# One adjacency load ahead of one x load, with new tables of steps and zero products, in an eight-layer graph and expert kernel

### What is the reference?

```python
x = x + _L0_gnn_ref(_layernorm(x, axis=-1), adj, nodemask, L0_gnn_W, L0_gnn_a)
x = x + _L0_ffn_ref(_layernorm(x, axis=-1), ...)      # Mamba2 block, 4 chunks of 128 rows
x = x + _L1_gnn_ref(...); x = x + _L1_ffn_ref(...)    # 8 experts, top 2
x = x + _L2_gnn_ref(...); x = x + _L2_ffn_ref(...)
x = x + _L3_gnn_ref(...); x = x + _L3_ffn_ref(...)

# the graph layer
Wh = jnp.einsum('bni,io->bno', h, W)
f1 = Wh @ a1
f2 = Wh @ a2
e = jax.nn.leaky_relu(f1[:, :, None] + f2[:, None, :], negative_slope=ALPHA)
scores = jnp.where(adj > 0, e, NEG_BIG)
attention = jax.nn.softmax(scores, axis=2)
h_prime = jnp.einsum('bij,bjo->bio', attention, Wh)
```

### What was edited?

SyncE issues the loads as x of graph 0, the three set-up weights, adjacency of graph 0, x of graph 1, adjacency of graph 1, where it issued both x ahead of both adjacencies. The bytes are the same. The order of steps on all four engines and the counts of zero products are replaced throughout. In layer 0, TensorE's list begins with the set-up and then the transpose of graph 0, where it began with that transpose, and VectorE takes graph 0's mask ahead of graph 1's statistics.

```diff
             for b in range(B):
                 sp.dma_start(env.X[:, b * N:(b + 1) * N]..., x_in[b]).then_inc(env.x_loaded[b], 16)
                 if b == 0:
                     load_gnn(sp, 0)
-            for b in range(B):
                 sp.dma_start(env.adj_in[:, b, :, :], adj[b]).then_inc(env.adj_loaded[b], 16)
             load_mamba(sp)
...
 FILL = {
-    "Z": [[8, 0], [10, 0], [9, 8], [0, 3]],
-    "XT": [[12, 4], [3, 0], [0, 1], [0, 10]],
-    "TRANS": [[[6, 0, 0, 2], [2, 2, 8, 4]], [[0, 3, 0, 2], [0, 3, 3, 2]], [[4, 2, 0, 0], [4, 3, 3, 2]], [[0, 0, 0, 0], [2, 3, 0, 0]]],
-    "experts XT": [[5, 0], [2, 0], [0, 0]],
-    "choice": [[4, 0], [6, 0], [1, 0]],
-    "state XT": [0, 1],
-    "conv": [1, 0],
-    "mix": [0, 0, 0, 1, 2, 2, 5, 1],
-    "gated": [0, 1, 0, 0, 0, 0, 1, 0],
+    "Z": [[0, 0], [8, 0], [7, 12], [0, 2]],
+    "XT": [[11, 9], [5, 0], [1, 1], [0, 7]],
+    "TRANS": [[[9, 3, 1, 1], [3, 8, 3, 3]], [[0, 5, 0, 2], [3, 0, 1, 4]], [[4, 7, 3, 2], [4, 2, 1, 1]], [[0, 1, 0, 0], [0, 0, 0, 0]]],
+    "experts XT": [[1, 4], [0, 0], [0, 0]],
+    "choice": [[4, 0], [4, 0], [6, 0]],
+    "state XT": [0, 0],
+    "conv": [1, 2],
+    "mix": [2, 0, 1, 1, 5, 1, 4, 0],
+    "gated": [0, 0, 2, 1, 1, 4, 3, 0],
 }
...
     "tensor": """
-        gnn 0 0 2, gnn set-up 0 0 0, gnn 0 0 4, gnn 0 1 2, gnn 0 0 7-8, gnn 0 1 4, gnn 0 0 9-10, gnn 0 1 7, gnn 0 0 11,
-        mamba set-up 0 0 1, gnn 0 1 8, gnn 0 0 12, gnn 0 1 9, gnn 0 0 13, gnn 0 1 10, gnn 0 0 14, gnn 0 1 11-13, mamba xT 0 0,
+        gnn set-up 0 0 0, gnn 0 0 2, gnn 0 0 4, gnn 0 1 2, gnn 0 0 7-8, gnn 0 1 4, gnn 0 0 9-10, gnn 0 1 7, gnn 0 0 11,
+        gnn 0 1 8-9, gnn 0 0 12-13, gnn 0 1 10, gnn 0 0 14, gnn 0 1 11, mamba set-up 0 0 1, gnn 0 1 12-13, mamba xT 0 0,
...
     "vector": """
-        gnn 0 0 0-1, gnn 0 1 0-1, gnn 0 0 2, gnn 0 0 6, gnn 0 1 2, gnn 0 0 7-9, gnn 0 1 6, gnn 0 0 10, gnn 0 1 7, gnn 0 0 11,
+        gnn 0 0 0-2, gnn 0 1 0, gnn 0 0 6, gnn 0 1 1-2, gnn 0 0 7-9, gnn 0 1 6, mamba set-up 0 0 0, gnn 0 0 10, gnn 0 1 7,
...
```

More of the change, by code:

```diff
@@ L1728 @@
     "tensor": """
-        gnn 0 0 2, gnn set-up 0 0 0, gnn 0 0 4, gnn 0 1 2, gnn 0 0 7-8, gnn 0 1 4, gnn 0 0 9-10, gnn 0 1 7, gnn 0 0 11,
-        mamba set-up 0 0 1, gnn 0 1 8, gnn 0 0 12, gnn 0 1 9, gnn 0 0 13, gnn 0 1 10, gnn 0 0 14, gnn 0 1 11-13, mamba xT 0 0,
-        gnn 0 1 14, mamba dt 0 0, mamba conv 0 0, mamba sums 0 0, mamba conv 0 1-2, mamba z 0 0-1, gnn set-up 0 0 1,
+        gnn set-up 0 0 0, gnn 0 0 2, gnn 0 0 4, gnn 0 1 2, gnn 0 0 7-8, gnn 0 1 4, gnn 0 0 9-10, gnn 0 1 7, gnn 0 0 11,
@@ L1732 @@
+        gnn 0 1 8-9, gnn 0 0 12-13, gnn 0 1 10, gnn 0 0 14, gnn 0 1 11, mamba set-up 0 0 1, gnn 0 1 12-13, mamba xT 0 0,
+        gnn 0 1 14, mamba dt 0 0, mamba conv 0 0, mamba sums 0 0, mamba conv 0 1-2, mamba z 0 0, gnn set-up 0 0 1, mamba z 0 1,
         mamba xT 1 0, mamba inputs 0 0, mamba dt 1 0, mamba conv 1 0, mamba carry 0 0, mamba mix 0 0, mamba inputs 0 1,
-        mamba conv 1 1, mamba project 0 0, mamba sums 1 0, mamba inputs 0 2, mamba mix 0 1, mamba conv 1 2, mamba square 0 0,
-        mamba carry 0 1, mamba z 1 0, mamba inputs 0 3, mamba mix 0 2, mamba project 0 1, mamba z 1 1, mamba carry 0 2,
@@ L1735 @@
[L1735 to L1753, removed]
@@ L1754 @@
-        moe 2 0 41, moe 2 1 10, moe 2 0 42, moe 2 1 11, moe 2 0 43, moe 2 1 12-14, moe 2 0 45, moe 2 1 15-43, moe 2 1 45
+        mamba sums 1 0, mamba project 0 0, mamba conv 1 1, mamba inputs 0 2, mamba carry 0 1, mamba mix 0 1, mamba square 0 0,
+        mamba conv 1 2, mamba mix 0 2, mamba carry 0 2, mamba project 0 1, mamba inputs 0 3, mamba z 1 0, mamba square 0 1,
+        mamba inputs 1 0, mamba z 1 1, mamba mix 0 3, mamba inputs 1 1, mamba carry 1 0, mamba project 0 2, mamba square 0 2,
@@ new lines @@
+        mamba mix 1 0, mamba project 0 3, mamba square 0 3, mamba carry 1 1, mamba inputs 1 2, mamba project 1 0, mamba mix 1 1,
+        mamba square 1 0, mamba carry 1 2, mamba inputs 1 3, mamba mix 1 2, mamba project 1 1, mamba square 1 1, mamba mix 1 3,
+        mamba project 1 2, mamba square 1 2, gnn 1 0 2, mamba project 1 3, mamba square 1 3, gnn 1 0 4, gnn 1 0 7-9, gnn 1 1 2,
+        gnn 1 1 4, gnn 1 0 10-11, gnn 1 1 7-8, gnn 1 0 12, gnn 1 1 9, gnn 1 0 13, gnn 1 1 10, gnn 1 0 14, gnn 1 1 11-13,
@@ new lines @@
+        moe 0 0 2, gnn 1 1 14, moe 0 0 3, moe 0 0 7, moe 0 0 6, moe 0 0 8, moe 0 1 2, moe 0 0 9, moe 0 1 3, moe 0 0 10-12,
+        moe 0 1 6, moe 0 0 13-15, moe 0 1 7, moe 0 0 16, moe 0 1 8-9, moe 0 0 18, moe 0 1 10-14, gnn 2 0 2, moe 0 1 15,
+        gnn 2 0 4, moe 0 1 16, gnn 2 0 7-9, moe 0 1 18, gnn 2 0 10-13, gnn 2 1 2, gnn 2 0 14, gnn 2 1 4, gnn 2 1 7-12, moe 1 0 2,
+        gnn 2 1 13, moe 1 0 7, moe 1 0 3, moe 1 0 8-9, gnn 2 1 14, moe 1 0 10, moe 1 0 6, moe 1 0 11-22, moe 1 1 2,
+        moe 1 0 23-31, moe 1 1 3, moe 1 0 32-38, moe 1 1 6-7, moe 1 0 39-40, moe 1 1 8-9, moe 1 0 41-42, moe 1 1 10-11,
@@ new lines @@
+        moe 1 0 44, moe 1 1 12-15, gnn 3 0 2, moe 1 1 16, gnn 3 0 4, moe 1 1 17, weights 2 0 0, moe 1 1 18, gnn 3 0 7,
+        moe 1 1 19, gnn 3 0 8, moe 1 1 20, gnn 3 0 9-10, moe 1 1 21-23, weights 2 0 1, gnn 3 0 11, moe 1 1 24-27, gnn 3 0 12-13,
+        moe 1 1 28, gnn 3 0 14, moe 1 1 29-31, weights 2 0 2, moe 1 1 32-37, gnn 3 0 15, moe 1 1 38, gnn 3 0 16, moe 1 1 39-42,
+        weights 2 0 3, gnn 3 0 17, moe 1 1 44, gnn 3 0 18-20, gnn 3 1 2, gnn 3 0 21, gnn 3 1 4, gnn 3 0 22-24, weights 2 0 4,
@@ new lines @@
+        gnn 3 1 7-9, gnn 3 0 25, weights 2 0 5, gnn 3 1 10, gnn 3 0 26-28, gnn 3 1 11, gnn 3 0 30, gnn 3 1 12, weights 2 0 6,
+        gnn 3 1 13, gnn 3 0 31, gnn 3 1 14-17, weights 2 0 7, gnn 3 1 18-19, moe 2 0 3, gnn 3 1 20, moe 2 0 4, moe 2 0 8,
+        gnn 3 1 21, moe 2 0 9, gnn 3 1 22-23, moe 2 0 10-11, gnn 3 1 24, moe 2 0 7, moe 2 0 12-13, gnn 3 1 25, moe 2 0 14,
+        gnn 3 1 26-27, moe 2 0 15, gnn 3 1 28, moe 2 0 16, gnn 3 1 30, moe 2 0 17-18, gnn 3 1 31, moe 2 0 19-33, moe 2 1 3,
+        moe 2 0 34, moe 2 1 4, moe 2 0 35-39, moe 2 1 7-9, moe 2 0 40-41, moe 2 1 10, moe 2 0 42-43, moe 2 1 11-12, moe 2 0 45,
@@ L1755 @@
+        moe 2 1 13-43, moe 2 1 45
     """,
     "scalar": """
[L1757 to L1778, removed]
@@ L1779 @@
-        moe 2 0 8, gnn 3 1 22, moe 2 0 5, moe 2 0 9, gnn 3 1 23, moe 2 0 10-12, gnn 3 1 24, moe 2 0 13, gnn 3 1 25, moe 2 0 14,
-        gnn 3 1 26, moe 2 0 15-16, gnn 3 1 27, moe 2 0 17, gnn 3 1 28, moe 2 0 18-23, gnn 3 1 30, moe 2 0 24-32, moe 2 1 3,
-        moe 2 0 33-38, moe 2 1 5, moe 2 0 39, moe 2 1 8-39
+        gnn set-up 0 0 0, gnn 0 0 3, gnn 0 0 5, gnn 0 0 7, gnn 0 1 3, gnn 0 0 8, gnn 0 1 5, gnn 0 0 9, gnn 0 1 7,
+        mamba set-up 0 0 1, gnn 0 0 10, gnn 0 1 8, gnn 0 0 11, mamba set-up 0 0 3-4, gnn 0 0 12, gnn 0 1 9, mamba set-up 0 0 5,
@@ new lines @@
+        gnn 0 0 13, gnn 0 1 10, gnn 0 0 16, gnn 0 1 11-13, mamba set-up 0 0 6, mamba xT 0 0, mamba dt 0 0, mamba conv 0 0,
+        gnn 0 1 16, mamba sums 0 0, mamba conv 0 1-2, gnn set-up 0 0 1, mamba z 0 0-1, mamba xT 1 0, mamba decays 0 0,
+        mamba exp 0 0, mamba inputs 0 0, mamba dt 1 0, mamba grow 0 1, mamba decays 0 1, mamba conv 1 0, mamba exp 0 1,
+        mamba square 0 0, mamba inputs 0 1, mamba decays 0 2, mamba grow 0 2-3, mamba conv 1 1, mamba inputs 0 2,
+        mamba decays 0 3, mamba exp 0 2, mamba decays 1 0, mamba exp 0 3, mamba decays 1 1, mamba rms 0 0, mamba conv 1 2,
@@ new lines @@
+        mamba grow 1 1, mamba inputs 0 3, mamba square 0 1, mamba sums 1 0, mamba z 1 0, mamba inputs 1 0, mamba exp 1 0,
+        mamba rms 0 1, mamba z 1 1, mamba square 0 2, mamba decays 1 2, mamba exp 1 1-2, mamba grow 1 2, mamba inputs 1 1,
+        mamba rms 0 2, mamba square 0 3, mamba decays 1 3, mamba rms 0 3, mamba grow 1 3, mamba exp 1 3, mamba inputs 1 2,
+        mamba square 1 0, mamba rms 1 0, mamba inputs 1 3, mamba square 1 1, mamba rms 1 1, mamba square 1 2-3, mamba rms 1 2-3,
@@ new lines @@
+        gnn 1 0 3, gnn 1 0 5, gnn 1 0 7-8, gnn 1 1 3, gnn 1 0 9, gnn 1 1 5, gnn 1 0 10, gnn 1 1 7, gnn 1 0 11, gnn 1 1 8,
+        gnn 1 0 12-13, gnn 1 1 9-13, moe 0 0 2, moe 0 0 4, moe 0 0 7-8, moe 0 1 2, weights 1 0 0, moe 0 0 9, moe 0 1 4,
+        weights 1 0 1, moe 0 0 10, weights 1 0 2, moe 0 0 11-14, moe 0 1 7-9, weights 1 0 3, moe 0 1 10-11, weights 1 0 4,
+        moe 0 1 12-13, gnn 2 0 3, moe 0 1 14, gnn 2 0 5, gnn 2 0 7-13, gnn 2 1 3, gnn 2 1 5, gnn 2 1 7, gnn 2 0 16, gnn 2 1 8-12,
+        moe 1 0 2, moe 1 0 7, gnn 2 1 13, moe 1 0 8, moe 1 0 4, moe 1 0 9-10, gnn 2 1 16, moe 1 0 11-18, weights 1 0 5,
@@ new lines @@
+        moe 1 0 19-24, weights 1 0 6, moe 1 0 25-28, moe 1 1 2, moe 1 0 29, weights 1 0 7, moe 1 0 30-36, moe 1 1 4,
+        moe 1 0 37-38, moe 1 1 7-15, gnn 3 0 3, moe 1 1 16, gnn 3 0 5, moe 1 1 17, gnn 3 0 7, weights 2 0 0, moe 1 1 18,
+        gnn 3 0 8, moe 1 1 19-23, weights 2 0 1, moe 1 1 24-26, gnn 3 0 12-13, moe 1 1 27-31, weights 2 0 2, moe 1 1 32-35,
```

(52 more changed lines are left out.)

16 lines of the change are left out of this document (10 added, 6 removed).

### What does the profiler show before the change?

One profiled execution on the slowest core, in us unless ns is written; L12 is line 12 of the kernel. 1 busy time (PEld: TensorE's weight loads), 2 busy tenths in 40 slices (PEclk: granted clock), 3 DMA queues, 4 the chain that ended last, 5 costly groups with the idle time before them and its releaser, 6 DMA issues.

```text
span 474.9 us, 7565 instructions; the slowest of 8 cores (471.2 to 474.9 us)
## 1 busy us (share of the span) xinstructions
PE 438.1 (92%) x2380; PEld 306.1 (64%) x2380; DVE 338.7 (71%) x881; ACT 329.9 (69%) x636; POOL 161.0 (34%) x262
## 2 busy tenths in 40 slices
...
DMA packets 30680, 30.19 MB, mean 64 GB/s; under 512 B 5216, under 2 KB 20352, under 8 KB 30640
## 3 DMA queue, kind: packets, MB, share of 16 engines
...
## 4 chain that ended last, share of the span: by engine, by line
PE 72%; DVE 10%; ACT 9%; issue 4%; DMA 3%; SPq 1%; POOL 0%; DVEq 0%; ACTq 0%
PE bank L719 6%; PE bank L721 6%; PE bank L720 6%; PE bank L733 5%; PE bank L69 5%; PE bank L738 4%; PE bank L740 4%; PE bank L739 4%; PE bank L415 4%; PE bank L425 3%; DMA probT<-in_adj 3%; ACT score L236 2%; PE bank L384 2%; DVE m_scaled_y L635 2%; PE bank L433 2%
## 5 line engine op out<-in xcount | busy, mean ns | idle before, releaser
L647 DVE TENSOR_TENSOR hl<-m_h,hh 128x512 fp32r<-128x512 f32 x96 | 68.0, 720 | 40.4 <-ACT m_h L572 39.9
L572 ACT ACTIVATE m_h<-bank,m_b 128x512 f32<-128x512 f32 x112 | 77.2, 691 | 10.4 <-PE bank L723 10.3
L571 ACT ACTIVATE hh<-bank,m_b 128x512 fp32r<-128x512 f32 x96 | 66.9, 697 | 24.5 <-PE bank L721 14.6
L719 PE MATMUL bank<-m_xh,w1h 128*128 128x512 f32 x128 | 62.3, 486 | 2.4 <-ACT m_h L572 1.7
L69 PE MATMUL bank<-zero_tile 128*128 128x512 bf16 x176 | 51.6, 416 | 10.7 <-DVE g_z_least L303 3.4
L721 PE MATMUL bank<-m_xh,w1l 128*128 128x512 f32 x128 | 50.6, 395 | 0.0
L720 PE MATMUL bank<-m_xl,w1h 128*128 128x512 f32 x128 | 50.0, 391 | 0.0
L303 DVE CUSTOM_DVE_ANT_0 score<-bank,mask 128x512 f32<-128x512 f32 x56 | 38.4, 686 | 12.7 <-PE bank L384 12.4
L218 ACT COPY probT<-bank 128x512 f32<-128x512 f32 x56 | 32.7, 586 | 20.5 <-PE bank L415 20.4
L309 DVE SCALAR_TENSOR_TENSOR score<-score 128x512 f32<-128x512 f32 x56 | 40.1, 717 | 0.0
L738 PE MATMUL bank<-hh,w2h 128*128 128x512 f32 x96 | 39.0, 406 | 0.0
...
## 6 DMA issues: line engine op xcount, KB each, us to landing
...
```

What stands on the lines that cost most here:

```text
L571: nc.scalar.activation(hh[:, s % HR, :], ps(env.h_bank[use]), ACT.Gelu, bias=w.b1[l][:, g:g + 1])
L572: nc.scalar.activation(h[:, slot(l, b, g), :], ps(env.h_bank[use]), ACT.Gelu, bias=w.b1[l][:, g:g + 1]).then_inc(drained, 1)
L647: nc.vector.tensor_tensor(hl[:, s % HR, :], h[:, slot(l, b, g), :], hh[:, s % HR, :].bitcast(F32), ALU.subtract)\
L719: nc.tensor.matmul(ps(env.h_bank[use]), w.w1h[l][:, e, cols], xh[:, b, :], start=True, stop=False)
```

### How fast was the old version?

| what | before |
|---|---|
| median of 3 runs | 477.73 us (476.31 to 478.66) |
| the profiled execution's own time | 476.67 us |
| its span on the slowest core | 474.9 us (cores: 471.2 to 474.9) |
| TensorE busy | 438.1 us, 92% of the span, 2380 matmuls |
| of these, products of the zero tile | 176, 51.6 us busy |
| VectorE, ScalarE, GpSimd busy | 338.7, 329.9, 161.0 us |
| share of TensorE in the chain that ended last | 72% |

### What did the forecast say?

The kernel was taken to start on a load (graph 1's adjacency, until 15.92 us) and then run on TensorE. The sum was 477.7 + 0.7 - 1 = 477.4 us, no change, between 471.5 and 483.5 us.

### Faster or slower?

Change in run time: +1.0%.

The changed kernel takes 481.21 us (480.4 to 485.11, 4 runs), against 477.73 us before (476.31 to 478.66, 3 runs). The ratio is 1.010, with a 95% interval of 1.006 to 1.014: slower by 1%. All times and ratios here leave out executions in which the cores of one die ran at a lower clock for a long stretch, such as a fourth one of the kernel before with 495.21 us.

What follows compares the result with a forecast made beforehand.

Steps and rivals of the forecast that it cites:

- The swap alone gives 0 us: Load order at the start: same bytes before graph 1's adjacency ends, both masks still ahead of the first score; 0 us.
- 0.7 us for the later start: Start of the kernel: later transpose and graph 1's later normalisation push the second mask; counted as plus 0.7 us.
- TensorE's start as a path to the second mask: Set-up and 11 zero products delay the first transpose some 3 us; about 2 us to spare before the second mask.
- The other tables change order without removing work, for which I count 0: All other step tables: order changes, no work removed; counted as 0, plus or minus 3 us.
- Minus 1 us from zero products in Mamba: Nine more before Mamba's projections: about 3 us back if they hold 2.4 GHz, else about 1 us cost; taken as minus 1.
- the row behind the forecast: Profile before, Mamba: TensorE idled at 95 to 98 us, then ran at half clock for some ten us.
- The other side: Slower case: reordered steps and later start open new waits, clock falls in one more stage; 483 us, slower's chance 0.32.
- a fall of ten us: TensorE's clock falling in one more stage: each such fall of ten us costs about 3 us.

### Why was the prediction wrong?

The forecast was 477.4 us and no change, within 471.5 to 483.5 us; measured were 481.21 us, 1.0% slower. The time lies within the range, the direction was missed. The main cause is that the first graph layer ends 3.8 us later (mean of the eight cores), and nothing behind takes up a shift. With new loads and tables in this layer only, the kernel took 1.0054 of the time before, and the last update of x came 3.4 us later (median of the cores). Mamba adds 2.5 us net. With its new tables as well the last update came 6.8 us later (ratio 1.012). The later layers give about 2 us back.

- **"The swap alone gives 0 us", and 0.7 us for the later start: too small.** The argument was that the same bytes come before the end of the second adjacency and that both masks stand ahead of the first score. The first half held: the second adjacency landed only 0.4 us later (median of the cores). But x of graph 1 landed at 13.0 us instead of 8.4 us. Before, its statistics (8.71 us) and normalisation (11.51 us) were done while the adjacencies were landing. Now they begin at 13.03 and 16.27 us and push the second mask, which starts at 17.30 us though its adjacency has landed at 16.1 us. The forecast had named this push inside its 0.7 us; the second mask is done 1.3 us later (mean). With the new order of loads under the old lists the kernel took 482.7 and 482.9 us, VectorE stood 5.88 us waiting for x, and the first mask started at 17.94 us, 6.4 us after its adjacency. The Trainium skill, "Perfetto Trace Analysis", section "Tensor Engine Instruction (MATMUL, LD_WEIGHTS)", says that ScalarE, VectorE and GpSimd are strictly first in, first out; the trace agrees, with the mask held by the statistics ahead of it.
- **TensorE's start as a path to the second mask: wrong.** The transpose did come some 3 us later, as forecast (11.49 instead of 7.91 us), but the set-up and eleven zero products ahead of it had no share in the mask that showed. With the old start the transpose ran at 7.97 us again and the second mask was 1.9 us late, not earlier. What that start is worth in time is open, as the clock then fell on all eight cores between 8 and 24 us, which it did on none in the change.
- **"The other tables change order without removing work, for which I count 0": this is the step that failed, and it failed in the first layer.** Behind the second mask the layer took 34.0 us instead of 31.5, so 2.5 us more, and the forecast had no term for it. It is not the clock's doing, as no core of the changed kernel fell in the first 60 us. VectorE's waits for the score products on TensorE grew from 1.6 us in one wait to 3.3 us in three between 17 and 52 us (the rows below, the slowest core of the kernel before and then after), and on all eight cores from 1.2 to 1.8 us to 2.6 to 4.4 us. With the old counts of zero products the layer ended no earlier. That the waits come from the new order of TensorE's list is argued from these rows. No run took that order alone, and the late start is a rival.

```profile
DVE score L303 <- PE bank L384: 1.6, 1, 1.6
```

```profile
DVE score L303 <- PE bank L384: 3.3, 3, 1.6
```

- **The same step in Mamba and behind it: large parts that nearly cancel.** Up to its first update of x Mamba took 3.4 us more. On cores where the clock did not fall, the new order alone lengthened this stage from 25.4 to 28.2 us. Falls between 60 and 74 us on seven of eight cores added up to 2.0 us. The later layers took 2.4 us less. That their gain nearly equals Mamba's loss is luck and was not foreseen. Which step of Mamba's order costs is not shown: putting a few steps of its first chunk back made the kernel 1.6% slower than before, as TensorE's clock then fell for up to 17.1 us near 84 us.
- **"Minus 1 us from zero products in Mamba": the size came near, but it is not shown to be theirs.** From Mamba's first to its last update the changed kernel took 0.9 us less (mean), with the 2.4 GHz level held on every core. But the row behind the forecast was one core's. In the kernel before only three of eight cores had the fall; on two of them the stage took 31.7 and 32.1 us instead of 29.6, and on the third nothing more. With the old counts and old order behind the new first layer it took 29.6 us on all eight cores. Their price was put at 1 us and counted only for the case that they did not help: 28 zero products stand where 15 stood, and 13 at 0.216 us from one start to the next are 2.8 us. Behind Mamba's old order they made Mamba 2.5 us longer (57.5 against 55.0 us on cores without a fall), behind the new order they cost nothing (57.7 against 57.9 us).
- **The other side was named as 483 us, through new waits and one more fall of the clock.** The mechanism is roughly what happened, with less loss: new waits in the first layer and in Mamba, seven cores with a fall near 60 to 74 us and all eight near 350 us. The clock's part is the smaller one. The first layer lost its 3.8 us without a fall, and the later layers, which hold the fall near 350 us, gained in sum. The forecast priced a fall of ten us at 3 us; in the kernel before one of 10.2 us cost 2.0 us.
